# First weights in memory of their own, two scatter turns, and a quarter of the sum on VectorE, in a two-layer attention and expert kernel

## The diff under test

All 24 pairs of W1 have a place: 12 in the ring and 12 in tiles that have been used up by then (attention scratch, normalized tokens, q and k). They are loaded as those tiles come free, with no wait for a multiplication of the experts. There are two turns (four copies) for all pairs, and no early read. In DRAM a copy is now laid out partition first, so that a quarter of a partition is 2 KB in one piece, and each quarter is one DMA; quarters 2 and 3 wait for 0 and 1 to land. Quarter 0 is added by VectorE, the others by TensorE. Silu's table is loaded ahead, gelu's after the token copies. The weights of layer 1's experts are loaded after the first stack has landed.

```diff
+        def w1_home(p):
+            if p < RING:
+                return w1r[:, p, :, :]
+            if p == 12:
+                cols = mem1[:, 5 * S + NP * D:5 * S + NP * D + 1024]
+            elif p < 15:
+                return xn[:, 8 * (p - 13):8 * (p - 13) + 8, :]
...
             for p in range(RING, NP):
-                sp.wait_ge(sm["s_h"], p - RING + 1)
-                sp.dma_start(w1r[:, p - RING, :, :], w1_v[:, 8 * p:8 * p + 8, :]).then_inc(s_w1[p - RING], 16)
-
-            sp.wait_ge(s_sc[2], 16 * turns_before(NP, 2))
-            for j in range(2):
-                sp.dma_start(accs2[:, j, :, :], acc_t[:, LATE + j, :, :]).then_inc(sm["s_acc2"], 16)
+                sp.wait_ge(s_w1[p - RING], 16)
...
+                if p == 18:
+                    sp.wait_ge(sm["s_S"], NT)
+                if p == 22:
+                    sp.wait_ge(sm["s_tr"], 2 * NT)
+                sp.dma_start(w1_home(p), w1_v[:, 8 * p:8 * p + 8, :]).then_inc(s_w1[p - RING], 16)
             for i in range(2):
-                sp.wait_ge(s_sc[i], 16 * turns_before(NP, i))
+                sp.wait_ge(s_sc[i], 16 * (NP // 2))
             sp.wait_ge(sm["s_h"], NP)
             for c in range(4):
                 b, t4 = chunk(c)
-                for j in range(LATE):
-                    sp.dma_start(accs[:, b, j, t4, :], acc_t[:, j, 4 * c:4 * c + 4, :]).then_inc(s_x[c], 16)
+                if c >= 2:
+                    sp.wait_ge(s_x[c - 2], 32)
+                sp.dma_start(accs[:, b, :, t4, :], acc_t[:, :, 4 * c:4 * c + 4, :]).then_inc(s_x[c], 16)
...
             load_stack(0)
+            stack_ready(sp, 0)
             load_experts()
...
             for p in range(NP):
                 pool.wait_ge(sm["s_ysc"], p + 1)
-                i = turn_of(p)
-                if turns_before(p, i):
-                    pool.wait_ge(s_sc[i], 16 * turns_before(p, i))
+                if p >= 2:
+                    pool.wait_ge(s_sc[p % 2], 16 * (p // 2))
...
-            for c in range(NC):
-                sum_early(c)
-            for c in range(NC):
-                sum_late(c)
+            for c in range(1, NC):
+                sum_up(c)
...
+            dve.wait_ge(s_x[0], 32)
+            nc.vector.tensor_tensor(accs[:, 0, 0:2, 0:4, :], accs[:, 0, 0:2, 0:4, :], accs[:, 0, 2:4, 0:4, :], ALU.add).then_inc(sm["s_sum0"], 1)
+            dve.wait_ge(sm["s_sum0"], 1)
+            nc.vector.tensor_tensor(accs[:, 0, 0, 0:4, :], accs[:, 0, 0, 0:4, :], accs[:, 0, 1, 0:4, :], ALU.add).then_inc(sm["s_sum0"], 1)
...
+            nc.scalar.activation(gelu_one[:, :], ident[:, 0:1], ACT.Silu)
             silus(0)
             roots(2, slice(0, BT))
             silus(1)
+            tokens_out(0)
             nc.scalar.activation(gelu_one[:, :], ident[:, 0:1], ACT.Gelu)
-            tokens_out(0)
```

More of the change, by code:

```diff
@@ L60, in build @@
     SPREAD0 = (NG * NU - AHEAD) // 2
[L62 to L70, removed]
     def gathered(n):
@@ L93, in build @@
         xn_rows = nc.dram_tensor("xn_rows", [T, D], fp32, kind="Internal").ap()
-        NACC, LATE = 6, 4
+        NACC = 4
         acc_rows = nc.dram_tensor("acc_rows", [NACC * T, D], fp32, kind="Internal").ap()
@@ L142, in build @@
         s_idx = sb("s_idx", [P, NP], u32)
+        s_tile_u = sb("s_tile_u", [P, NP], u32)
+        s_row = sb("s_row", [P, NP])
         probs = mem1[:, S:3 * S].rearrange("p (a s) -> p a s", a=2)
@@ L165, in build @@
         w2s_flat = w2s[:, :, :].rearrange("p a b -> p (a b)")
-        accs = w1r_flat[:, 0:LATE * T].rearrange("p (b a t d) -> p b a t d", b=B, a=LATE, d=D)
-        accs2 = qk_mem[:, :, :].rearrange("p a (t d) -> p a t d", d=D)
+        accs = w1r_flat[:, 0:NACC * T].rearrange("p (b a t d) -> p b a t d", b=B, a=NACC, d=D)
+        def w1_home(p):
[5 more added lines that the diff above has]
+                return xn[:, 8 * (p - 13):8 * (p - 13) + 8, :]
+            elif p < 17:
+                cols = xnT[:, 1024 * (p - 15):1024 * (p - 15) + 1024]
+            elif p == 17:
+                cols = logits
+            elif p < 22:
+                cols = qk_mem[:, (p - 18) // 2, 1024 * (p % 2):1024 * (p % 2) + 1024]
+            else:
+                cols = probs[:, p - 22, :]
+            return cols.rearrange("p (a m) -> p a m", m=P)
         identb = sb("identb", [P, P], bf16)
@@ L192, in build @@
         s_tile = sb("s_tile", [P, 2, 6])
-        latT = w1r_flat[0:2 * LAT, LATE * T:LATE * T + T]
+        latT = w1r_flat[0:2 * LAT, NACC * T:NACC * T + T]
         parts_mem = w2s_flat.bitcast(bf16)
@@ L265, in build @@
                  "s_fin2 s_perm s_btr s_bte s_mscr s_ot s_ote s_pj1 s_fin1 s_vz s_smw s_lnb "
-                 "s_xgt s_xge s_h s_hr s_ht s_hbias s_gelu s_yd s_yt s_y s_ysc s_accz s_acc2 s_sum s_finp s_out").split()
+                 "s_xgt s_xge s_h s_hr s_ht s_hbias s_gelu s_yd s_yt s_y s_ysc s_accz s_sum0 s_sum s_finp s_out").split()
         sm = {n: sem(n) for n in names}
@@ L270, in build @@
         s_w1 = [sem(f"s_w1_{i}") for i in range(RING)]
-        s_sc = [sem(f"s_sc{i}") for i in range(3)]
+        s_sc = [sem(f"s_sc{i}") for i in range(2)]
         s_stk = [sem(f"s_stk{i}") for i in range(3)]
@@ L279, in build @@
         xn_t = xn_rows.rearrange("(t p) d -> p t d", p=P)
-        acc_t = acc_rows.rearrange("(a t p) d -> p a t d", p=P, a=NACC)
+        acc_t = acc_rows.rearrange("(a p t) d -> p a t d", p=P, a=NACC)
         w1_v = a["L0_ffn_W1"].rearrange("e s d m -> d (e s) m")
@@ L405, in _ @@
             for p in range(RING, NP):
-                sp.wait_ge(sm["s_h"], p - RING + 1)
-                sp.dma_start(w1r[:, p - RING, :, :], w1_v[:, 8 * p:8 * p + 8, :]).then_inc(s_w1[p - RING], 16)
-            sp.wait_ge(s_sc[2], 16 * turns_before(NP, 2))
-            for j in range(2):
-                sp.dma_start(accs2[:, j, :, :], acc_t[:, LATE + j, :, :]).then_inc(sm["s_acc2"], 16)
+                sp.wait_ge(s_w1[p - RING], 16)
+                if p == 13:
+                    sp.wait_ge(sm["s_xrows"], 64)
+                    sp.wait_ge(sm["s_xtr"], NC)
+                if p == 15:
+                    sp.wait_ge(sm["s_pj"], 3 * NC)
+                if p == 17:
+                    sp.wait_ge(sm["s_t3"], CAP // 8)
+                if p == 18:
[3 more added lines that the diff above has]
+                sp.dma_start(w1_home(p), w1_v[:, 8 * p:8 * p + 8, :]).then_inc(s_w1[p - RING], 16)
             for i in range(2):
-                sp.wait_ge(s_sc[i], 16 * turns_before(NP, i))
+                sp.wait_ge(s_sc[i], 16 * (NP // 2))
             sp.wait_ge(sm["s_h"], NP)
@@ L550, in _ @@
                                         in_=xg[:, p, :], in_offset=None,
-                                        compute_op=ALU.add).then_inc(s_sc[i], 16)
+                                        compute_op=ALU.add).then_inc(s_sc[p % 2], 16)
             def build_v(g):
@@ L699, in values @@
                 if i == WEIGHT_STEP:
-                    pe.wait_ge(sm["s_cc"], 4)
+                    pe.wait_ge(sm["s_cc"], 6)
                 for j in range(BT):
@@ L739, in up @@
                     last = nc.tensor.matmul(pS[64 * e:64 * e + 64, p % 2, 0:512], xgT[:, p % 2, 64 * e:64 * e + 64],
-                                            w1r[:, p % RING, NS * e:NS * e + NS, :], start=True, stop=True)
+                                            w1_home(p)[:, NS * e:NS * e + NS, :], start=True, stop=True)
                 last.then_inc(sm["s_h"], 1)
@@ L851, in sum_bank, with sum_up @@
                 return pS[:, 0, 512 * c:512 * c + 512] if c < 2 else (pM, pH)[c % 2][:, :]
-            def sum_early(c):
+            def sum_up(c):
+                b, t4 = chunk(c)
                 if c == 3:
                     pe.wait_ge(sm["s_bte"], 3)
[L857 to L866, removed]
+                pe.wait_ge(s_x[c], 32)
+                for j in range(NACC):
                     last = nc.tensor.matmul(sum_bank(c), ident[:, :], accs[:, b, j, t4, :].rearrange("p t d -> p (t d)"),
-                                            start=False, stop=(j == LATE - 1))
+                                            start=(j == 0), stop=(j == NACC - 1))
                 last.then_inc(sm["s_sum"], 1)
-            for c in range(NC):
-                sum_early(c)
-            for c in range(NC):
-                sum_late(c)
+            for c in range(1, NC):
+                sum_up(c)
             turn_tokens(0)
@@ L1182, in _ @@
             nc.vector.memset(half_off[64:P, :], float(S)).then_inc(sm["s_ones"], 1)
-            so3 = s_off[:, 0:THIRD].rearrange("p (n r) -> p n r", r=3)
-            so2 = s_off[:, THIRD:NP].rearrange("p (n r) -> p n r", r=2)
+            so = s_off[:, :].rearrange("p (n two) -> p n two", two=2)
             for h in range(2):
-                part = slice(64 * h, 64 * h + 64)
-                for c in range(3):
-                    nc.vector.memset(so3[part, :, c], float(T * (2 * c + h))).then_inc(sm["s_ones"], 1)
```

(21 more changed lines are left out.)

## What the kernel has to compute

```python
# layer 0 experts: E=48, S=4, D=128, M=128, K=32, T=2048 tokens, cap=64 tokens for each expert
vals, idx = jax.lax.top_k((xf @ Wr.T).T, cap)
w = jax.nn.softmax(vals, axis=-1)
xg = xf[idx]                                               # gather
h = gelu(einsum('ecd,esdm->ecsm', xg, W1) + b1[:, None])   # W1: 24 pairs of experts, 512 KB a pair
y = einsum('ecsm,esmk->ecsk', h, W2) + b2[:, None]
y = y.reshape(E, cap, D) * w[..., None]
out = jnp.zeros_like(xf).at[idx.reshape(-1)].add(y.reshape(-1, D))   # scatter with add
# then
x = x + s * silu(out); xn = layernorm(x)
# layer 1: q, k, v from latents of xn, 16 heads of 8, causal attention; 8 routed experts
```

## Where the time went without the edit

| what | us |
|---|---|
| median of 3 runs | 578.77 |
| the profiled execution | 581.79 |
| its span in the trace | 580.1 |
| first W1 multiplication starts | 111.2 |
| the 12 reloads of W1 are issued | 112.3 to 134.2 |
| the 24 scatters start, first to last | 119.62 to 171.30 |
| reading back the late four copies is issued from | 174.69 |
| TensorE starts adding them | 181.25 |
| the first silu of the sum | 187.93, behind a table load of 1.28 |
| the table load for gelu ahead of the copies of the turned tokens | 1.28 |
| first scores of layer 1 | 223.80 |
| busy share: TensorE 87%, VectorE 69%, ScalarE 55%, GpSimd 25% | |

### One profiled run, no edit

How to read it: one execution, slowest core, us unless ns; L and a number is a source line. 1 busy time by engine, 2 the same in 40 slices (tenths; PEclk the granted TensorE clock), 3 DMA queues, 4 the chain that set the end, 5 groups by cost and what they waited for, 6 DMA issues and landing times. The chain is left out here.

```text
span 580.1 us, 10112 instructions
## 1 busy us (share of the span) xinstructions
PE 503.1 (87%) x3366; PEld 266.9 (46%) x3366; DVE 400.2 (69%) x1162; ACT 316.5 (55%) x641; POOL 146.5 (25%) x175
## 2 busy tenths in 40 slices
PE   3979989899948867867999999999999999999882
PEld 2647777665523333612335445455454454554321
DVE  7589553266700884998788888888888888874135
ACT  2445556556501663432576766666666566666673
POOL 3000036556850000102642021020120210211772
PEclk9999999999958967555899999999999999999996
DMA  4999996397379149820113012021030120000112
GB/s 128 247 138 235 275 287 161 92 279 159 37 173 253 37 154 277 268 94 16 35 49 94 11 41 75 17 80 38 14 103 10 27 89 15 15 10 9 28 47 72
DMA packets 106024, 60.76 MB, mean 105 GB/s; under 512 B 30378, under 2 KB 100292, under 8 KB 104772
## 3 DMA queue, kind: packets, MB, share of 16 engines
q1 hardware_dynamic: 100724, 54.86, 37.4%
q0 software_dynamic: 5248, 5.25, 5.1%
HBM read 42.68 MB, written 17.39 MB: 104 GB/s over the span
## 5 line engine op out<-in xcount | busy, mean ns | idle before, releaser
L1742 ACT ACTIVATE qk_mem<-pT 128x512 f32<-128x512 f32 (+3 forms) x320 | 146.1, 493 | 108.5 <-PE pT L936 105.4
L1421 DVE CUSTOM_DVE_ANT_0 pS<-pS,causal_row 128x640 f32<-128x640 f32 (+7 forms) x256 | 188.8, 779 | 21.9 <-PE pS L914 20.5
L914 PE MATMUL pS<-w1r 72*128 72x512 bf16 (+3 forms) x384 | 102.8, 359 | 9.8 <-DVE negm L1421 6.4
L936 PE MATMUL pT<-w1r 75*128 75x512 bf16 (+3 forms) x320 | 103.6, 337 | 4.9 <-ACT qk_mem L1742 2.0
L586 POOL TENSOR_SCALAR_AFFINE_SELECT qk_mem<-qk_mem 128x512 f32<-128x512 f32 x64 | 42.7, 667 | 213.0 <-ACT qk_mem L1742 187.8
L951 PE MATMUL pM<-qk_mem,xnT 128*32 128x512 f32 (+3 forms) x768 | 82.7, 502 | 7.4 <-DVE w2s L1497 4.1
L936 PEld LDWEIGHTS pT<-w1r 75*128 75x128 bf16 x320 | 32.6, 102 | 54.0 <-ACT qk_mem L1742 36.8
L914 PEld LDWEIGHTS pS<-w1r 72*128 72x128 bf16 x384 | 36.3, 105 | 40.0 <-DVE negm L1421 20.3
L534 POOL DMA_INDIRECT mem<-xn_rows,g_idx x24 | 23.1, 962 | 83.1 <-DVE s_idx L1279 72.3
L548 POOL DMA_INDIRECT acc_rows<-mem,s_idx x24 | 37.1, 1547 | 23.6 <-DMA acc_rows<-mem,s_idx 9.9
L1421 DVE DVE_READ_ACCUMULATOR2_ANT negm<- 128x1 f32 x256 | 35.8, 140 | 0.0
(11 more groups left out here) (292 smaller groups left out, 758.7 us busy)
## 6 DMA issues: line engine op xcount, KB each, us to landing
w1r<-in_L_ffn_W_dram SPq DMA_DIRECT2D x24, 512.0 KB, 6.8
acc_rows<-mem SPq DMA_DIRECT2D x6, 1024.0 KB, 10.2
w1r<-q_scr SPq DMA_DIRECT2D x24, 192.0 KB
w1r<-k_scr SPq DMA_DIRECT2D x24, 192.0 KB
w1r<-acc_rows SPq DMA_DIRECT2D x16, 256.0 KB, 5.0
w2s<-in_L_ffn_W_dram SPq DMA_DIRECT2D x4, 768.0 KB, 12.8
mem<-in_L_ffn_w_dram SPq DMA_DIRECT2D x1, 2048.0 KB, 12.0
mem<-in_L_ffn_w_dram SPq DMA_DIRECT2D x8, 256.0 KB, 6.5
```

The costliest lines, as they stand in the source:

```text
L914: last = nc.tensor.matmul(pS[:, u % 2, at:at + w], stack(0, g)[0:KQ, h, qt * P:qt * P + P], stack(1, g)[0:KQ, h, k0:k0 + w], start=True, s ...
L936: nc.tensor.matmul(bank, stack(1, g)[0:KM, j, kt * P:kt * P + P], stack(0, g)[0:KM, j, q0:q0 + cols], start=True, stop=True).then_inc(sm[" ...
L1421: last = nc.vector.tensor_tensor_reduce(row, row, causal_row[:, S - keys:S], 1.0, -3.0e38, ALU.add, ALU.max, negm[:, j + h, qt:qt + 1])
L1742: nc.scalar.activation(pr1[:, n % 2, j, 0:cols], pT[:, j % 2, 0:cols], ACT.Exp, scale=SC1).then_inc(sm["s_e1"], 1)
```

## Timing with the edit

| | before | changed |
|---|---|---|
| median of 20 runs, us | 584.48 (577.2 to 592.47) | 576.02 (571.04 to 583.56) |
| span of the profiled execution, us | 580.1 | 577.4 |
| mean granted clock of it | 0.921 | 0.905 |
| first W1 multiplication starts | 111.22 | 109.73 |
| first / last scatter starts | 119.62 / 171.30 | 118.13 / 166.00 |

The granted clock is a share of 2.4 GHz, so 0.50 is 1.2 GHz. The diagonal masks are the causal masks that GpSimd lays over the scores of layer 1; they serve as marks of the same place in both programs.

A forecast was written before the change was run, and what follows sets the result against it. The prediction took the kernel, where the change acts, to be bound by the scatters, not arithmetic. Its terms, 6.2 + 1 + 2 - 0.3 = 8.9 us, gave about 570 us, range 565 to 575.

The forecast's parts named there:

- the wait: Among the last scatters on GpSimd: the scatter of pair 21 sat idle 3.46 us for a landing.
- the lag of the scatters: At the scatters' end: late copies were read only from 174.69 us, about 14 us after TensorE's work was done.
- the early read: Read of two copies at 158.98 us among the last scatters, said to cause most of their lag; dropped by the change.
- the pace of two turns: Scatters 2.03 us apart from 119.6 us: last starts at 166.3, lands at 169.7; 168.5 was taken, a gain of 6.2 us.
- The way to a slower end: Scatters still need 5.5 us each, pace 2.77 us, last landing near 187 us, kernel about 587 us; chance of slower 0.05.
- small terms: Beside the scatters: gelu's table 1 us, holding experts' weights 2 us, small VectorE steps and later experts costing some 0.3 us.
- the sum: Adding the copies after the read: little gain expected, as TensorE still adds three quarters, at the low clock at first.
- Moving gelu's table load (1.28 us) off the token copies: At the token copies: taking this table load away was to give about 1 us.
- Holding the experts' weights until the stack has landed: Before layer 1's scores: was to take most of TensorE's 3.15 us wait for the first stack, counted as 2 us.

The follow-up runs named there:

- second trace: The changed kernel itself run once more with nothing altered; four times of 572.41, 574.13, 580.09 and 585.41 us.
- two kernels whose clock was still low at 294 us: The changed kernel with the experts' weights not held back, 579.31 us, and the changed kernel with quarter 0 summed on TensorE again, 579.87 us.

## Review

### Why the prediction was wrong in its time and near in its gain

**The measured outcome.** The kernel is faster by 1.2%, and the largest single cause is that the last four scatters into the output copies no longer share the DMA engines with an early 2 MB read. From the scatter of pair 19 to that of pair 23 the kernel before took 12.00 us and the changed one 8.09 and 8.25 in its two traces; with a 2 MB read alone put back it took 11.97. Taking away the reloads of W1 gained nothing of its own among the scatters. It made up for the step from three turns to two: from pair 0 to 19 it took 39.68 us before, 39.78 and 41.39 changed, and 47.23 with the reloads alone put back.

The rest of the gain lies around it. At the first scores of layer 1 the two traces of the changed kernel led by 9.07 and 6.23 us:

| stretch | lead gained, first trace | second trace |
|---|---|---|
| up to the first scatter | 1.49 | 0.64 |
| pair 0 to pair 19 | -0.10 | -1.71 |
| pair 19 to pair 23 | 3.91 | 3.75 |
| last scatter to the read of the copies | -0.46 | -0.40 |
| read to the last silu | 1.95 | 0.85 |
| last silu to the last load of the stack | 1.58 | 1.59 |
| from there to the first scores | 0.70 | 1.51 |

**The step that failed: the base.** The prediction took a gain of 8.9 us off 578.77 us, the median of three runs of the kernel before (577.2 to 579.44), and gave 570 us, with a range of 565 to 575. Over 20 runs the kernel before has a median of 584.48 us, and none of 26 further ones was below 581.24. The changed kernel measured 576.02 us. The gain in the medians is 584.48 - 576.02 = 8.46 us, close to the forecast; the time missed the range by 1 us because the base was 5.7 us low and the range had no room for that. Why those three runs came out low is not known, as no clock was recorded for them.

**What the range should have held: TensorE's clock.** Both kernels have executions at a higher and at a lower mean clock. Fourteen runs of before at 0.92 or more took 581.24 to 585.0 us (median 582.7), and twelve of the changed kernel at 0.917 or more 571.04 to 574.75 (median 573.5): 9.1 us apart. Five of before at 0.902 to 0.907 took 589.18 to 592.98 us (median 589.5), and nine of the changed kernel at 0.903 to 0.906 took 579.12 to 581.21 (median 580.3): 9.2 us apart. So runs at the lower clock are some 7 us longer, nearly as much as the change gives. The Trainium skill, "TensorE: Matmul & The Clock Gate", Part 1, says that the window over which the clock gate watches TensorE runs free of the kernel, so that the same kernel has a varying number of matmuls at the low clock. Two traces of the changed kernel agree that it varies, with the clock back before 272 us in one and after 286 us in the other. What decides between the two here, and whether the change makes the late return more frequent, stays open: 11 of 24 runs of the changed kernel had a mean clock of 0.906 or less, 5 of 26 of before 0.907 or less, and these counts are small.

**The scatters: the wait was right, its share and the gain were not.** The prediction put most of the lag of the scatters down to the early read. The last scatter before started 11.0 us after VectorE's last scaling had ended (160.26 us), and the read accounts for about 4 of these. Without it the last scatter still starts 7.2 and 8.9 us after the last scaling has ended (158.76 and 159.73 us). What remains is the pace of two turns, 47.87 / 23 = 2.08 and 49.64 / 23 = 2.16 us a scatter, close to the forecast 2.03. By that pace alone the forecast had the last landing at 169.7; it then took 168.5, as if the scatters could partly keep up with VectorE, which they did not. The read was issued from 169.85 in one trace and from 172.41 in the other, a gain of 4.8 and 2.3 us instead of 6.2. The way to a slower end, 5.5 us for each landing with only two in flight, did not come: two scatters of one turn are 4.2 to 4.3 us apart in the mean. (Its own terms give 588 us for it, not 587.) The Trainium skill, "DMA: Bandwidth & Descriptors", section "Issuing engines are not separate DMA queues", says that DMAs issued by different engines run on the same 16 DMA engines and interleave. The trace agrees: a read issued by SyncE made one scatter issued by GpSimd wait 4.02 us.

**Missed gains and small terms.** The prediction counted nothing ahead of the pairs, but there were 0.64 to 1.49 us: by the traces, fewer copies to zero let a small load through that VectorE had waited 6.44 us for. It expected nothing from the sum; from the read to the last silu the traces give 1.95 and 0.85 us less than before. With quarter 0 given back to TensorE that stretch was 0.1 to 1.2 us longer, so VectorE's quarter is a small part; how the rest divides between the faster read and the table of silu loaded ahead was not tested. Moving gelu's table load (1.28 us) off the token copies was put at 1 us, and the stretch in which it stood became 1.6 us shorter. Holding the experts' weights until the stack has landed was put at 2 us, most of a wait of TensorE of 3.15 us. That wait is still 3.38 and 1.81 us in the two traces, and the stack landed 0.7 and 1.5 us sooner than before; with the weights not held it took 8.48 us from its last load to the first scores instead of 7.13 and 6.32. So the gain of the scatters and of the stack came out smaller than forecast, that ahead of the pairs and in the sum larger, and that the total came near 9 us is partly luck.

### What to carry to other kernels

A chain of read-modify-write DMAs paced by its own landings is lengthened by a bulk transfer that falls among them, unless it has slack to catch up: the reloads of W1 cost 6 to 7.5 us with two turns, while three turns had made up for them by pair 19. A transfer among the last links leaves no time to catch up. Move such transfers to where nothing waits for a landing, and look at what stands behind them in the issuing queue. When the clock makes runs of one program differ by as much as the change is worth, three runs are no base: forecast the difference, compare runs at like clock, and follow the lead from milestone to milestone to see where it was lost.

### What the runs showed of the hardware that was not expected

Reading the four copies back went faster once a quarter of a partition lay in one piece of 2 KB instead of pieces of 512 B, and was issued as 4 DMAs instead of 16. The same 4.2 MB are read in both, in 8448 packets before and 2112 in the second trace of the changed kernel. Rates in equal slices of 0.625 us from 170 to 195 us, before and changed:

```profile
GB/s 26 0 35 70 0 36 69 0 0 104 335 323 269 225 292 330 320 288 287 293 294 292 291 289 289 290 291 290 292 290 288 284 127 38 2 0 0 0 0 0
```

```profile
GB/s 0 69 52 318 396 419 406 406 410 380 387 341 400 390 400 367 387 406 393 370 26 0 0 26 0 0 0 0 0 0 0 0 0 0 0 0 0 0 0 0
```

About 290 GB/s became 390. No run changed the pieces and the number of DMAs apart. The profile puts the DMA engines at 98% busy or more in both while the read runs (from 176 to 180 us), so it was not the issuing that held the read back before. Nor had I expected that the return of TensorE's clock could come at least 14 us apart in two executions that were within 0.2 us of each other at the 4th mask: 13.06 us against 17.85 from there to the 5th, and 20.7 us in two kernels whose clock was still low at 294 us.
